# Rotated queries and keys laid out by halves of the positions, in scratch and in tiles, in an fp32 transformer block on one core

## The chip, the cores and the metric

The kernel runs on one core of one Trainium2 chip. The metric is the device time of one execution in microseconds. Before the change three executions took 2167.07, 2170.19 and 2180.64 us; their median, 2170.19 us, is the time that a change is measured against.

## The reference, cut to what matters

One block of a diffusion transformer in float32, with x of 4 batches x 1024 positions x 512, 16 heads of 32, and a feed-forward part of 2048:

```python
mod = (silu(c) @ wmod).reshape(4, 6, 1, 512)          # sa, ca, ga, sb, cb, gb
h = layernorm(x) * (1 + ca) + sa
q, k, v = split_heads(h @ Wq.T), split_heads(h @ Wk.T), split_heads(h @ Wv.T)
q, k = rope(q), rope(k)
scores = where(causal, q @ k.T / sqrt(32), -inf)
x = x + ga * ((softmax(scores) @ v) @ Wo.T)
h = layernorm(x) * (1 + cb) + sb
gate, up = split(h @ w_gate_up.T)
x = x + gb * ((silu(gate) * up) @ w_down.T)
```

## The kernel before, in words

Every fp32 product is made of three products of a high and a low part ("hi" and "lo"). The program is a row of blocks, one behind the other, each of which ends only when all its engines have come to its end: `project`, `attend`, `merge`, `mlp`. The change touches the first two and what they share.

**`project`** goes over 8 tiles of 512 positions. For each tile TensorE makes four pairs (n = 0 to 3: two pairs of q, two of k), each 128 partitions x 2 halves x 512; VectorE and GpSimd rotate them, ScalarE and GpSimd split them into `r_hi` and `r_lo` (`r_split`, L489 and L448), and SyncE stores the two parts into the scratch tensors `q_hi`, `q_lo`, `k_hi`, `k_lo` in HBM (`store_r`, L297): one transfer of 512 KB for each part, in runs of 2 KB. The buffers of pair n are those of pair n-2, so `r_split` on ScalarE waits on L492 until the stores of pair n-2 have landed.

**Staging** (`stage_terms`, L162): for each batch and each group of four heads (16 groups in all) twelve transfers of 256 KB bring the terms of q and k from the scratch into two operand tiles, `q` and `k`, of 98 partitions: three terms of 32 rows (hi, hi, lo for q; hi, lo, hi for k), each term in two transfers of 16 partitions, and two rows more (96 and 97). A tile's row is 4 heads x 1024 positions; before, a row of scratch is one head's 1024 positions, and so a transfer is 16 partitions x 4 runs of 4 KB. The tiles are named `top`, `second`, `third` and `attend_qs`/`attend_ks`, in turn for the four groups of a batch.

Three stagings stand in special places, since all are issued on SyncE's one queue in the order of the program:

- group 0 of batch 0 (`top`) is issued at the start of tile 6, ahead of that tile's stores of r (L316);
- group 1 (`second`) is issued in tile 7 ahead of the last pair's stores (L288); SyncE then waits on L321 for all stores of r to land before the block may end;
- groups 2 and 3 (`third`, `attend_qs`) are issued first thing in `attend` (L870), with the values of each group (512 KB, L828) between them.

From then on a group's tiles are refilled for the next batch one group after they were last read (L847).

**Row maxima** (`RowMaxima`): while the attention of one group runs, TensorE also makes the scores of the next group in 38 units (`products`, L107), VectorE takes their maxima (`reduce`, L125), TensorE transposes the 32 x 128 maxima (`turn`, L133), and VectorE writes their negatives as a hi and a lo part of 32 partitions x 128 (`negate`, L140). `store` (L154) sends each of the two as rows 96 and 97 of the next group's q tile: two transfers of 16 KB, on SyncE's queue for 15 groups and on ScalarE's for the first. TensorE's first scores of the next group (L891) wait on L888 until both have landed. Within a group the order on TensorE is fixed by a plan (`plan`, L736) that the change leaves alone.

Of the kernel before, what the change touches and what calls it, by code (L numbers as in the profile page):

```python
# [19 lines left out]
F32R = mybir.dt.float32r  # L20
# [4 lines left out]
P = 128  # L25
# [37 lines left out]
class RowMaxima:  # L63
# [10 lines left out]
    def __init__(self, nc, ctx):  # L74
        def sb(name, shape, dt=F32):
            return ctx.enter_context(nc.sbuf_tensor(f"top_{name}", shape, dt))

        def sem(name):
            return ctx.enter_context(nc.semaphore(f"top_{name}"))

        self.nc = nc

        with nc.sbuf_tensor("slots", [P, 4, KT, D], F32) as slots:
            self.slots = slots
        self.q, self.k = sb("q", [P, HG, S], F32R), sb("k", [P, HG, S], F32R)
# [3 lines left out]
        self.maxima = sb("maxima", [P, HG, self.QT])  # L89
# [6 lines left out]
        operands = [self.ROWS + 2, HG, S]  # L96
# [10 lines left out]
    def products(self, pe, b, g, n, score, q, k):  # L107

        nc = self.nc
        first, heads, t, e, keys = self.UNITS[n]  # L110
        banks = score.shape[1]
        slot = n % banks
        pe.wait_ge(self.unit_read, (b * NG + g) * self.NU + n + 1 + self.CR_UNIT - banks)
        for i in range(heads):
            at = i * keys
            last = nc.tensor.matmul(score[:, slot, at:at + keys], q[0:self.ROWS, first + i, t * P:(t + 1) * P],  # L116
                                    k[0:self.ROWS, first + i, e * TILE:e * TILE + keys], start=i == 0, stop=True,
                                    skip_group_check=i > 0)
        if self.diagonal(t, e):
            last_keys = score[:, slot, 0:heads * keys].rearrange("p (i k) -> p i k", k=keys)[:, :, keys - P:]  # L120
            mask = self.mask_r[:].rearrange("p (o k) -> p o k", o=1).broadcast_to([P, heads, P])
            last = nc.tensor.matmul(last_keys, self.ident_r[:], mask, start=False, stop=True, skip_group_check=True)  # L122
        last.then_inc(self.unit_done, 1)

    def reduce(self, dve, b, g, n, score):  # L125

        i, heads, t, e, keys = self.UNITS[n]
        to = self.maxima[:, i:i + heads, t] if self.diagonal(t, e) else self.first[:, i:i + heads, t - self.QT // 2]
        dve.wait_ge(self.unit_done, (b * NG + g) * self.NU + n + 1)
        scored = score[:, n % score.shape[1], 0:heads * keys].rearrange("p (i k) -> p i k", k=keys)  # L130
        self.nc.vector.reduce_max(to, scored, AX.X).then_inc(self.unit_read, 1)  # L131

    def turn(self, pe, b, g, score):  # L133

        gg, n = b * NG + g, len(self.UNITS)
        pe.wait_ge(self.merged, gg + 1)
        self.nc.tensor.transpose(score[0:HG * self.QT, n % score.shape[1], 0:P],
                                 self.maxima[:].rearrange("p i t -> p (i t)"), self.ident[:]).then_inc(self.unit_done, 1)

    def negate(self, dve, b, g, score):  # L140

        nc, gg, n = self.nc, b * NG + g, len(self.UNITS)
        half = self.maxima[:, :, self.QT // 2:]
# [4 lines left out]
        dve.wait_ge(self.m_stored, (gg + 1) * 2 * DMA)  # L148
        nc.vector.tensor_scalar(self.m_hi[:], turned, -1.0, None, ALU.mult).then_inc(self.m_hi_done, 1)
# [4 lines left out]
    def store(self, engine, b, g, q):  # L154

        engine.wait_ge(self.unit_read, (b * NG + g + 1) * self.NU + self.CR_UNIT)
        for n, m in enumerate((self.m_hi, self.m_lo)):
            engine.dma_start(raw(q[self.ROWS + n:self.ROWS + n + 1]).rearrange("r i (t q) -> r (i t) q", q=P),
                         raw(m[:])).then_inc(self.m_stored, DMA)


def stage_terms(sp, b, g, q, k, q_d, k_d, staged):  # L162

    for dst, src, order in ((q, q_d, (0, 0, 1)), (k, k_d, (0, 1, 0))):
        for term, part in enumerate(order):
            rows = src[part].rearrange("(b g a h i f) s -> b g h a f i s", b=B, g=2, a=2, h=2, i=HG)
            for a in range(2):
                at = term * DK + a * HALF
                sp.dma_start(raw(dst[at:at + HALF]), rows[b, g // 2, g % 2, a]).then_inc(staged, DMA)


def project(nc, top, x, wqkv, cT, wmod, cos, sin, ident_d, mask_d, q_d, k_d, v_d, gates, modc):
# [12 lines left out]
    with ExitStack() as ctx:  # L185
# [69 lines left out]
        def _(sp):  # L255
# [41 lines left out]
            def store_r(i, u, n):  # L297
# [16 lines left out]
            for i in range(2):  # L314
                sp.wait_ge(r_stored[i], 2 * DMA * (2 * 2 + 1))
# [3 lines left out]
            sp.wait_ge(top.m_stored, 2 * 2 * DMA)  # L319
            for i in range(2):  # L320
                sp.wait_ge(r_stored[i], 2 * DMA * (2 * NT + 1))  # L321

        @block.vector
        def _(dve):
# [3 lines left out]
            dve.sem_inc(top.unit_read, top.CR_UNIT)  # L328
            dve.sem_inc(top.m_stored, 2 * DMA)
            nc.vector.memset(eps[:], EPS)  # L330
# [41 lines left out]
            def tile(i, u, last=False, late=False):  # L372
# [6 lines left out]
                for n in range(4):  # L379
# [4 lines left out]
                    if late:  # L384
                        nc.vector.memset(raw(top.k[top.ROWS:top.ROWS + 2, n]), 1.0).then_inc(ones_set, 1)
                    if not last and n in (1, 2):
# [88 lines left out]
        def _(act):  # L475
# [3 lines left out]
            for i in range(2):  # L479
                act.sem_inc(r_stored[i], 2 * DMA)  # L480

# [190 lines left out]
class ForMerge:  # L672
# [4 lines left out]
    def __init__(self, nc, ctx, top):  # L677
        self.nc, self.ctx = nc, ctx
        operands = [top.ROWS + 2, HG, S]
        with nc.sbuf_tensor("place_of_second", [P, 2, HG, S], F32R), \  # L680
                nc.sbuf_tensor("third_q", operands, F32R) as third_q, nc.sbuf_tensor("third_k", operands, F32R) as third_k:
# [17 lines left out]
def attend(nc, top, to_come, x, woT, gates, q_d, k_d, v_d, ctx_d):  # L699
# [62 lines left out]
    with ExitStack() as ctx:  # L762
# [14 lines left out]
        SIDE |= {(3, LAST[0] + 1 + k): (2, k) for k in range(KT)}  # L777
        qs = to_come.used_q + [sb(f"qs{g}", [ROWS + 2, HG, S], F32R) for g in range(3, NG)]
        ks = to_come.used_k + [sb(f"ks{g}", [ROWS + 2, HG, S], F32R) for g in range(3, NG)]
        vs = [sb(f"vs{g}", [P, QT, HG * DK]) for g in range(NG)]  # L780
# [99 lines left out]
        def _(pe):  # L880
            pe.sem_inc(pv_done, CR_PV)

            def scores(b, g, s, i):
# [3 lines left out]
                if s == 0 and i == 0:  # L887
                    pe.wait_ge(top.m_stored, (gg + 2) * 2 * DMA)  # L888
# [78 lines left out]
        def _(dve):  # L967
# [32 lines left out]
            def group(b, g, first, last):  # L1000
# [3 lines left out]
                for n in range(len(UNITS)):  # L1004
# [4 lines left out]
                    if first and g + 2 < NG and n % 8 == 7:  # L1009
                        nc.vector.memset(raw(ks[g + 2][ROWS:ROWS + 2, n // 8]), 1.0).then_inc(ones_done, 1)  # L1010
                if not final:
# [941 lines left out]
def block_program(nc, x, wqT, wkT, wvT, woT, w_guT, w_downT, cT, wmod, cos, sin, ident, mask, out):  # L1953
    def scratch(name, shape):
        return nc.dram_tensor(name, shape, F32).ap()

    q_d = [scratch(f"q_{part}", [B * D, S]) for part in ("hi", "lo")]
    k_d = [scratch(f"k_{part}", [B * D, S]) for part in ("hi", "lo")]
    v_d = scratch("v", [B * 2 * S, D // 2])
# [49 lines left out]
```

## Time and profile before

| | |
|---|---|
| median of three executions | 2170.19 us |
| the profiled execution's own time | 2173.55 us |
| its span, first to last instruction | 2171.8 us |
| TensorE busy | 2026.6 us (93%) |
| VectorE, GpSimd, ScalarE busy | 1284.9, 1070.4, 904.0 us |
| DMA of SyncE's queue | 231.37 MB, 44.3% of 16 engines' span |

The profile is of one execution. Its numbered parts give the busy time of each engine, the span in 40 slices of 54.3 us, the DMA queues, the chain that ended last, the costliest instructions and the DMA issues with the median time from issue to landing. Of the trace behind it four views are used: who waited for whom; the busy time, granted clock and DMA rate of chosen stretches; the instructions in order of time; and the DMA issues of a stretch with their times to landing. In these, "L891" is line 891 of the kernel, and "PEld" is TensorE's weight load, which runs beside its matmuls.

### The profile page before, as it was taken

How to read it: one execution, taken by the hardware profiler on the slowest of the kernel's cores; microseconds unless marked ns; L12 is line 12 of the kernel's file. 1: busy time of each engine (PE TensorE's matmuls, PEld its weight loads, DVE VectorE, ACT ScalarE, POOL GpSimd, SP SyncE). 2: the span in 40 equal slices, each digit the busy share in tenths (PEclk: the TensorE clock that was granted, in tenths of full speed). 3: DMA queues.
4: the chain of work that ended last, by engine and by line, in shares of the span. 5: the costliest groups of instructions: out<-in, count | busy, mean ns of one | idle time of the engine just before them, and what ended most of it. 6: DMA issues, size and time to landing. Idle time of an engine off the chain costs nothing. (4 is left out here: it accounts for less than half of the span.)

```text
span 2171.8 us, 32012 instructions
## 1 busy us (share of the span) xinstructions
PE 2026.6 (93%) x10676; PEld 1480.3 (68%) x10676; DVE 1284.9 (59%) x1963; ACT 904.0 (42%) x1706; POOL 1070.4 (49%) x759
## 2 busy tenths in 40 slices
PE   6999986699999999999886999999999999999998
PEld 5888864355554555554765887878887887878876
DVE  7675654577777777774886555545554555445532
ACT  2222212355555565564113444345442454334522
POOL 4565542244443343445675455554375545654434
PEclk9999997899999999999998999999999999999999
DMA  7545549876776786612772212322123211422113
GB/s 280 194 167 193 141 150 170 123 113 103 109 111 102 111 111 101 117 50 79 239 273 97 73 49 73 112 75 67 54 88 107 77 52 52 133 68 73 39 39 107
DMA packets 178891, 242.83 MB, mean 112 GB/s; under 512 B 10256, under 2 KB 101680, under 8 KB 177712
## 3 DMA queue, kind: packets, MB, share of 16 engines
q1 hardware_dynamic: 172304, 231.37, 44.3%
q10 hardware_dynamic: 6432, 9.47, 1.3%
q8 instruction: 87, 1.43, 0.3%
q14 instruction: 68, 0.56, 0.1%
HBM read 164.77 MB, written 75.51 MB: 111 GB/s over the span
## 5 line engine op out<-in xcount | busy, mean ns | idle before, releaser
L1048 ACT ACTIVATE attend_probs<-attend_trans 128x512 f32<-128x512 f32 (+3 forms) x768 | 336.3, 493 | 287.2 <-PE attend_trans L891 284.2
L131 DVE TENSOR_REDUCE top_maxima<-attend_score 128x1 f32<-128x384 f32 (+3 forms) x330 | 196.6, 633 | 110.1 <-PE attend_score L122 110.0
L1090 POOL TENSOR_SCALAR_AFFINE_SELECT attend_probs<-attend_probs 128x512 f32<-128x512 f32 x128 | 81.5, 637 | 297.5 <-ACT attend_probs L1048 297.5
L131 DVE TENSOR_REDUCE top_first<-attend_score 128x1 f32<-128x512 f32 x240 | 155.4, 685 | 34.4 <-PE attend_score L116 33.9
L907 PE MATMUL attend_acc<-attend_probs,attend_vs 128*32 128x512 f32 (+3 forms) x1536 | 164.3, 500 | 1.1 <-POOL attend_probs L1090 0.7
L1642 PE MATMUL mlp_banks<-feed_rows_h,feed_w1h 128*128 128x512 f32 x448 | 141.3, 397 | 18.3 <-ACT mlp_hidden L1651 13.9
L1642 PE MATMUL mlp_banks<-feed_rows_h,feed_w0h 128*128 128x512 f32 x448 | 141.1, 397 | 14.8 <-issue 10.9
L1547 POOL TENSOR_TENSOR feed_w0l<-mlp_sums,feed_w0h 128x768 fp32r<-128x768 f32 (+1 forms) x62 | 80.1, 1292 | 132.1 <-ACT feed_w0h L1541 132.1
L1547 POOL TENSOR_TENSOR feed_w1l<-mlp_sums,feed_w1h 128x768 fp32r<-128x768 f32 (+1 forms) x62 | 80.2, 1293 | 131.4 <-ACT feed_w1h L1541 131.4
L1642 PE MATMUL mlp_banks<-feed_rows_l,feed_w1h 128*128 128x512 f32 x448 | 140.3, 395 | 0.0
L1642 PE MATMUL mlp_banks<-feed_rows_h,feed_w1l 128*128 128x512 f32 x448 | 140.2, 394 | 0.0
L1642 PE MATMUL mlp_banks<-feed_rows_l,feed_w0h 128*128 128x512 f32 x448 | 139.9, 394 | 0.0
L1642 PE MATMUL mlp_banks<-feed_rows_h,feed_w0l 128*128 128x512 f32 x448 | 139.6, 393 | 0.0
L1863 DVE TENSOR_TENSOR mlp_third<-mlp_banks,mlp_third 128x512 f32<-128x512 f32 x64 | 44.3, 692 | 156.3 <-ACT mlp_third L1651 156.3
L1791 ACT ACTIVATE mlp_hidden<-mlp_hidden 128x512 f32<-128x512 f32 x64 | 40.6, 634 | 221.6 <-DVE mlp_hidden L1859 221.6
L1111 POOL TENSOR_TENSOR top_v_out<-attend_probs 128x2048 f32<-128x2048 f32 x16 | 73.5, 4594 | 95.0 <-ACT attend_probs L1048 95.0
L1923 POOL TENSOR_TENSOR mlp_wd1l<-mlp_wd_raw,mlp_wd1h 128x512 fp32r<-128x512 f32 x32 | 59.7, 1864 | 110.0 <-ACT mlp_wd1h L1819 110.0
L1642 PEld LDWEIGHTS mlp_banks<-feed_rows_h,feed_w1h 128*128 128x128 f32 x448 | 84.6, 191 | 38.1 <-issue 16.4
L1766 PE MATMUL mlp_banks<-mlp_wd1h,mlp_hid1h 128*128 128x512 f32 x256 | 102.1, 399 | 8.8 <-POOL mlp_wd1l L1923 8.8
L1642 PEld LDWEIGHTS mlp_banks<-feed_rows_h,feed_w0h 128*128 128x128 f32 x448 | 86.0, 193 | 33.6 <-issue 15.4
L451 POOL TENSOR_TENSOR project_r_lo<-project_r,project_r_hi 128x1024 fp32r<-128x1024 f32 x32 | 77.0, 2405 | 51.1 <-ACT project_r_hi L493 51.1
L1766 PE MATMUL mlp_banks<-mlp_wd1l,mlp_hid1h 128*128 128x512 f32 x256 | 101.7, 397 | 0.0
(224 smaller groups left out, 5092.3 us busy)
## 6 DMA issues: line engine op xcount, KB each, us to landing
feed_raw<-w_guT SPq DMA_DIRECT2D x62, 512.0 KB, 4.4
mlp_wd_raw<-w_downT SPq DMA_DIRECT2D x64, 256.0 KB, 2.7
project_xt<-x SPq DMA_DIRECT2D x8, 1024.0 KB, 6.2
q_hi<-project_r_hi SPq DMA_DIRECT2D x16, 512.0 KB, 2.8
q_lo<-project_r_lo SPq DMA_DIRECT2D x16, 512.0 KB, 3.7
k_hi<-project_r_hi SPq DMA_DIRECT2D x16, 512.0 KB, 2.8
k_lo<-project_r_lo SPq DMA_DIRECT2D x16, 512.0 KB, 3.7
v<-top_v_out SPq DMA_DIRECT2D x32, 256.0 KB, 3.8
```

Of the source, the lines that this page charges most:

```text
L131: self.nc.vector.reduce_max(to, scored, AX.X).then_inc(self.unit_read, 1)
L451: nc.gpsimd.tensor_tensor(r_lo[n % 2][:], r[n % 2][:], raw(r_hi[n % 2][:]), ALU.subtract).then_inc(r_lo_done, 1)
L907: last = nc.tensor.matmul(acc[i * DK:(i + 1) * DK, 0, off:], vs[g][:, j, i * DK:(i + 1) * DK], probs[s % BUFS][:, i, off:], start=j == 0, ...
L1048: nc.scalar.activation(probs[s % BUFS][:, i, off:], trans[:, (s * HG + i) % RING, off:], ACT.Exp, scale=SCALE).then_inc(exp_done, 1)
L1090: nc.gpsimd.affine_select(block_, block_, [[0, HG], [1, P]], ALU.is_ge, 0.0, base=0, channel_multiplier=-1).then_inc(masked, 1)
L1111: nc.gpsimd.tensor_tensor(total[:], so_far[:], probs[s % BUFS][:], ALU.add).then_inc(added, 1)
L1547: self.nc.gpsimd.tensor_tensor(lo, source, raw(hi), ALU.subtract).then_inc(self.w_lo_done, 1)
L1642: last = self.nc.tensor.matmul(banks[:, j % 2 * 3 + bank], self.w[j % 2][ws][:, w_at, k], self.rows[hs][:, rows_at, k], start=which in (1, ...
L1766: last = nc.tensor.matmul(banks[:, s], hid_s[j % 2][hs][:, s // SUB, s % SUB * P:(s % SUB + 1) * P], wd[j % 2][ws][:], start=j == 0 and on ...
L1791: nc.scalar.activation(hidden[:, j, 0], hidden[:, j, 0], ACT.Silu).then_inc(silu1_done, 1)
L1863: nc.vector.tensor_tensor(third[:, j % 2], banks[:, j % 2 * 3 + 2], third[:, j % 2], ALU.add).then_inc(up2, 1)
L1923: nc.gpsimd.tensor_tensor(wd[j % 2][1][:], wd_raw[j % 2][:], raw(wd[j % 2][0][:]), ALU.subtract).then_inc(wd_lo_done, 1)
```

## The change

The scratch tensors of q and k get a row for every (batch, half of the heads, half of the dimension, pair, frequency), which holds first the four heads' positions 0 to 511 and then their positions 512 to 1023. The operand tiles, and the maxima, get the same order: half, head, position. The weights' columns and the cosine and sine tables are put into the matching order on the host. A transfer of staging is then 16 partitions x one run of 16 KB. What a store of r writes is no longer one pattern for both halves `a`, so each store becomes two of 256 KB (64 stores of the projection become 128), and the two stores of the negated maxima become four of 8 KB, one for each half of the positions. The semaphore counts follow.

```diff
-        self.q, self.k = sb("q", [P, HG, S], F32R), sb("k", [P, HG, S], F32R)
+        self.q, self.k = sb("q", [P, 2, HG, TILE], F32R), sb("k", [P, 2, HG, TILE], F32R)
...
-            last = nc.tensor.matmul(score[:, slot, at:at + keys], q[0:self.ROWS, first + i, t * P:(t + 1) * P],
-                                    k[0:self.ROWS, first + i, e * TILE:e * TILE + keys], start=i == 0, stop=True,
+            last = nc.tensor.matmul(score[:, slot, at:at + keys], q[0:self.ROWS, t // SUB, first + i, t % SUB * P:(t % SUB + 1) * P],
+                                    k[0:self.ROWS, e, first + i, 0:keys], start=i == 0, stop=True,
...
         engine.wait_ge(self.unit_read, (b * NG + g + 1) * self.NU + self.CR_UNIT)
         for n, m in enumerate((self.m_hi, self.m_lo)):
-            engine.dma_start(raw(q[self.ROWS + n:self.ROWS + n + 1]).rearrange("r i (t q) -> r (i t) q", q=P),
-                         raw(m[:])).then_inc(self.m_stored, DMA)
+            for half in range(2):
+                to = raw(q[self.ROWS + n:self.ROWS + n + 1, half]).rearrange("r i (t q) -> r (i t) q", q=P)
+                rows = slice(half * HG * self.QT // 2, (half + 1) * HG * self.QT // 2)
+                engine.dma_start(to, raw(m[rows])).then_inc(self.m_stored, DMA)
...
-            rows = src[part].rearrange("(b g a h i f) s -> b g h a f i s", b=B, g=2, a=2, h=2, i=HG)
+            rows = src[part].rearrange("(b g a h f) c -> b g h a f c", b=B, g=2, a=2, h=2)
             for a in range(2):
                 at = term * DK + a * HALF
-                sp.dma_start(raw(dst[at:at + HALF]), rows[b, g // 2, g % 2, a]).then_inc(staged, DMA)
+                sp.dma_start(raw(dst[at:at + HALF]).rearrange("f u i s -> f (u i s)"), rows[b, g // 2, g % 2, a]).then_inc(staged, DMA)
...
                 for part, src in enumerate((r_hi[n % 2], r_lo[n % 2])):
-                    to = dst[part].rearrange("(b g a p) (u s) -> b u g p a s", b=B, g=2, a=2, u=2)
-                    sp.dma_start(to[i, u, n % 2], raw(src[:])).then_inc(r_stored[n % 2], DMA)
+                    to = dst[part].rearrange("(b g a x) (u i s) -> b u g a x i s", b=B, g=2, a=2, u=2, i=HG)
+                    for a in range(2):
+                        sp.dma_start(to[i, u, n % 2, a], raw(src[:, a])).then_inc(r_stored[n % 2], DMA)
...
-                act.wait_ge(r_stored[n % 2], (t * 2 + n // 2 + 1) * 2 * DMA)
+                act.wait_ge(r_stored[n % 2], (t * 2 + n // 2 + 1) * 4 * DMA)
...
-                nc.tensor.matmul(trans[:, (s * HG + i) % RING, off:], ks[g][:, i, j * P:(j + 1) * P],
-                                 qs[g][:, i, c * TILE + off:(c + 1) * TILE], start=True, stop=True).then_inc(trans_done, 1)
+                nc.tensor.matmul(trans[:, (s * HG + i) % RING, off:], ks[g][:, j // SUB, i, j % SUB * P:(j % SUB + 1) * P],
+                                 qs[g][:, c, i, off:], start=True, stop=True).then_inc(trans_done, 1)
...
-    q_d = [scratch(f"q_{part}", [B * D, S]) for part in ("hi", "lo")]
+    q_d = [scratch(f"q_{part}", [B * D // HG, HG * S]) for part in ("hi", "lo")]
...
-        return np.asarray(w).reshape(2, H // 2, HALF, 2, D).transpose(4, 0, 3, 1, 2).reshape(D, D)
+        return np.asarray(w).reshape(2, 2, HG, HALF, 2, D).transpose(5, 0, 4, 1, 3, 2).reshape(D, D)
```

The first place is SyncE's queue at the start of tile 6, where the staging of `top` stands ahead of the stores of pairs 0 and 1 of q. The sizes are those of the destination; x4 is four in a row. Before:

```order
L169 DMA top_q<-q_hi 16x4x1024 x4
L169 DMA top_q<-q_lo 16x4x1024 x2
L169 DMA top_k<-k_hi 16x4x1024 x2
L169 DMA top_k<-k_lo 16x4x1024 x2
L169 DMA top_k<-k_hi 16x4x1024 x2
L303 DMA q_hi<-project_r_hi 128x2x512
L303 DMA q_lo<-project_r_lo 128x2x512
```

With the change (its lines are numbered three or four higher there):

```order
L172 DMA top_q<-q_hi 16x4096 x4
L172 DMA top_q<-q_lo 16x4096 x2
L172 DMA top_k<-k_hi 16x4096 x2
L172 DMA top_k<-k_lo 16x4096 x2
L172 DMA top_k<-k_hi 16x4096 x2
L307 DMA q_hi<-project_r_hi 32x4x512 x2
L307 DMA q_lo<-project_r_lo 32x4x512 x2
```

The twelve transfers of staging keep their number, size and place; each row of 16 partitions is now one run. The stores behind them are twice as many. The staging of `second` and the last stores of k stand to each other in the same way.

The second place is SyncE's queue in `attend`, where the first negated maxima (of `second`) stand behind the values of group 3 and ahead of the next staging. Before:

```order
L828 DMA attend_vs<-v 128x8x128
L158 DMA second_q<-top_hi 1x32x128
L158 DMA second_q<-top_lo 1x32x128
L169 DMA top_q<-q_hi 16x4x1024 x4
```

With the change:

```order
L832 DMA attend_vs<-v 128x8x128
L162 DMA second_q<-top_hi 1x16x128 x2
L162 DMA second_q<-top_lo 1x16x128 x2
L172 DMA top_q<-q_hi 16x4096 x4
```

The place is the same, and four transfers of half the size stand where two stood; the same is so for all 15 groups on this queue, and on ScalarE's queue for the first.

## Rows read from the trace of the kernel before

**Rows 1.** The page: busy us of each engine (share of the span), instructions.

```profile
PE 2026.6 (93%) x10676; PEld 1480.3 (68%) x10676; DVE 1284.9 (59%) x1963; ACT 904.0 (42%) x1706; POOL 1070.4 (49%) x759
```

**Rows 2.** The page: busy tenths of the 16 DMA engines in 40 slices.

```profile
DMA  7545549876776786612772212322123211422113
```

**Rows 3.** Waits, 250 to 320 us: engine and line, for what, us, times, longest.

```profile
ACT project_r_hi L493 <- DMA q_lo<-project_r_lo: 10.8, 1, 10.8
...
PE v_ps L583 <- ACT top_v_out L500: 6.7, 1, 6.7
```

**Rows 4.** Order of time, TensorE after three stalls: start, us, instruction, idle before.

```profile
283.51 2.08 PE L583 MATMUL v_ps<-project_wvh,project_h0h 128*128 128x512 f32 x4 [6.69 <-ACT top_v_out L500]
...
288.78 1.10 PE L583 MATMUL v_ps<-project_wvh,project_h0h 128*128 128x512 f32 x4
...
360.62 2.69 PE L891 MATMUL attend_trans<-top_q,top_k 98*128 98x512 f32 x5 [19.54 <-DVE attend_ones L970]
...
419.17 1.22 PE L891 MATMUL attend_trans<-second_q,second_k 98*128 98x512 f32 x2 [16.31 <-DMA second_q<-top_lo]
```

**Rows 5.** Waits, whole span, SyncE's queue.

```profile
SPq L321 <- DMA k_lo<-project_r_lo: 9.0, 1, 9.0
```

**Rows 6.** Stretches, first stagings: busy us by engine, granted clock, DMA share, GB/s.

```profile
255.00:278.00 23.00, 21.82 (x103) 17.57 (x101) 17.49 (x25) 4.64 (x6) 12.41 (x8) 1.00 1.04 134
...
332.00:356.00 24.00, 9.09 (x41) 6.79 (x39) 5.14 (x10) 3.17 (x5) 5.05 (x2) 0.74 1.04 114
356.00:359.00 3.00, 0.00 (x0) 0.00 (x0) 0.00 (x0) 0.00 (x0) 0.00 (x0) 0.50 1.02 344
359.00:362.00 3.00, 1.38 (x3) 0.83 (x3) 0.09 (x1) 0.51 (x2) 0.00 (x0) 0.50 1.07 366
366.00:392.00 26.00, 24.74 (x163) 13.89 (x166) 20.75 (x34) 13.20 (x29) 10.72 (x5) 0.98 1.04 123
...
404.00:416.00 12.00, 0.00 (x0) 0.00 (x0) 0.70 (x1) 0.00 (x0) 1.29 (x2) 0.53 1.05 157
```

**Rows 7.** Stretches, later stagings, the same columns.

```profile
588.00:606.00 18.00, 18.00 (x131) 9.87 (x129) 14.50 (x25) 9.12 (x22) 6.05 (x5) 1.00 1.04 147
...
828.00:851.00 23.00, 23.00 (x158) 13.01 (x155) 17.95 (x32) 12.31 (x26) 11.50 (x5) 1.00 1.04 118
...
891.00:894.00 3.00, 3.00 (x23) 1.64 (x26) 2.56 (x5) 1.78 (x5) 0.64 (x1) 1.00 1.04 300
```

**Rows 8.** Order of time: a store of r (SyncE's queue), ScalarE's last copy.

```profile
261.73 0.41 SPq L303 DMA_DIRECT2D q_hi<-project_r_hi  x1
...
341.68 0.58 ACT L500 ACTIVATE top_v_out<-v_ps 128x512 f32<-128x512 f32 x1
```

**Rows 9.** Order of time, SyncE's queue: stores of negated maxima.

```profile
460.45 0.51 SPq L158 DMA_DIRECT2D third_q<-top_hi  x1
461.00 0.59 SPq L158 DMA_DIRECT2D third_q<-top_lo  x1
...
499.66 0.53 SPq L158 DMA_DIRECT2D attend_qs<-top_hi  x1
...
538.93 0.51 SPq L158 DMA_DIRECT2D top_q<-top_hi  x1
...
578.74 0.52 SPq L158 DMA_DIRECT2D second_q<-top_hi  x1
...
895.86 0.51 SPq L158 DMA_DIRECT2D second_q<-top_hi  x1
```

**Rows 10.** Order of time, TensorE: first scores of a group, two of them.

```profile
463.75 0.19 PEld L891 LDWEIGHTS attend_trans<-third_q,third_k 98*128 98x128 f32 x1
...
542.90 0.30 PEld L891 LDWEIGHTS attend_trans<-top_q,top_k 98*128 98x128 f32 x2 [0.58 <-DMA top_q<-top_lo]
```

**Rows 11.** DMA issues at 460 and at 539 us: KB, us to landing.

```profile
third_q<-top_lo SPq DMA_DIRECT2D x1, 16.0 KB, 2.2
...
top_q<-top_lo SPq DMA_DIRECT2D x1, 16.0 KB, 3.4
```

More of the change, by code:

```diff
@@ L88, in __init__ @@
         self.mask_r = sb("mask_r", [P, P], F32R)
-        self.maxima = sb("maxima", [P, HG, self.QT])
+        self.maxima = sb("maxima", [P, 2, HG, self.QT // 2])
         self.first = sb("first", [P, HG, self.QT // 2])
@@ L94, in __init__ @@
         self.V_STORED = 4 * DMA * (NT + 1)
-        operands = [self.ROWS + 2, HG, S]
+        operands = [self.ROWS + 2, 2, HG, TILE]
         with nc.sbuf_tensor("second_q", operands, F32R) as self.second_q, nc.sbuf_tensor("second_k", operands, F32R) as self.second_k:
@@ L127, in reduce @@
         i, heads, t, e, keys = self.UNITS[n]
-        to = self.maxima[:, i:i + heads, t] if self.diagonal(t, e) else self.first[:, i:i + heads, t - self.QT // 2]
+        half, t_in = divmod(t, self.QT // 2)
+        to = self.maxima[:, half, i:i + heads, t_in] if self.diagonal(t, e) else self.first[:, i:i + heads, t_in]
         dve.wait_ge(self.unit_done, (b * NG + g) * self.NU + n + 1)
@@ L137, in turn @@
         self.nc.tensor.transpose(score[0:HG * self.QT, n % score.shape[1], 0:P],
-                                 self.maxima[:].rearrange("p i t -> p (i t)"), self.ident[:]).then_inc(self.unit_done, 1)
+                                 self.maxima[:].rearrange("p u i t -> p (u i t)"), self.ident[:]).then_inc(self.unit_done, 1)
     def negate(self, dve, b, g, score):
         nc, gg, n = self.nc, b * NG + g, len(self.UNITS)
-        half = self.maxima[:, :, self.QT // 2:]
+        half = self.maxima[:, 1]
         turned = score[0:HG * self.QT, n % score.shape[1], 0:P]
@@ L147, in negate @@
         dve.wait_ge(self.unit_done, (gg + 1) * self.NU)
-        dve.wait_ge(self.m_stored, (gg + 1) * 2 * DMA)
+        dve.wait_ge(self.m_stored, (gg + 1) * 4 * DMA)
         nc.vector.tensor_scalar(self.m_hi[:], turned, -1.0, None, ALU.mult).then_inc(self.m_hi_done, 1)
@@ L314, in _ @@
             for i in range(2):
-                sp.wait_ge(r_stored[i], 2 * DMA * (2 * 2 + 1))
+                sp.wait_ge(r_stored[i], 4 * DMA * (2 * 2 + 1))
             stage_terms(sp, 0, 0, top.q, top.k, q_d, k_d, staged)
@@ L318, in _ @@
                 tile(NT // 2 - 1, u, True)
-            sp.wait_ge(top.m_stored, 2 * 2 * DMA)
+            sp.wait_ge(top.m_stored, 2 * 4 * DMA)
             for i in range(2):
-                sp.wait_ge(r_stored[i], 2 * DMA * (2 * NT + 1))
+                sp.wait_ge(r_stored[i], 4 * DMA * (2 * NT + 1))
         @block.vector
@@ L328, in _ @@
             dve.sem_inc(top.unit_read, top.CR_UNIT)
-            dve.sem_inc(top.m_stored, 2 * DMA)
+            dve.sem_inc(top.m_stored, 4 * DMA)
             nc.vector.memset(eps[:], EPS)
@@ L384, in tile @@
                     if late:
-                        nc.vector.memset(raw(top.k[top.ROWS:top.ROWS + 2, n]), 1.0).then_inc(ones_set, 1)
+                        nc.vector.memset(raw(top.k[top.ROWS:top.ROWS + 2, n // 2, n % 2 * 2:n % 2 * 2 + 2]), 1.0).then_inc(ones_set, 1)
                     if not last and n in (1, 2):
@@ L479, in _ @@
             for i in range(2):
-                act.sem_inc(r_stored[i], 2 * DMA)
+                act.sem_inc(r_stored[i], 4 * DMA)
             def split(i, u, some):
@@ L678, in __init__ @@
         self.nc, self.ctx = nc, ctx
-        operands = [top.ROWS + 2, HG, S]
-        with nc.sbuf_tensor("place_of_second", [P, 2, HG, S], F32R), \
+        operands = [top.ROWS + 2, 2, HG, TILE]
+        with nc.sbuf_tensor("place_of_second", [P, 2, 2, HG, TILE], F32R), \
                 nc.sbuf_tensor("third_q", operands, F32R) as third_q, nc.sbuf_tensor("third_k", operands, F32R) as third_k:
@@ L777, in attend @@
         SIDE |= {(3, LAST[0] + 1 + k): (2, k) for k in range(KT)}
-        qs = to_come.used_q + [sb(f"qs{g}", [ROWS + 2, HG, S], F32R) for g in range(3, NG)]
-        ks = to_come.used_k + [sb(f"ks{g}", [ROWS + 2, HG, S], F32R) for g in range(3, NG)]
+        qs = to_come.used_q + [sb(f"qs{g}", [ROWS + 2, 2, HG, TILE], F32R) for g in range(3, NG)]
+        ks = to_come.used_k + [sb(f"ks{g}", [ROWS + 2, 2, HG, TILE], F32R) for g in range(3, NG)]
         vs = [sb(f"vs{g}", [P, QT, HG * DK]) for g in range(NG)]
@@ L887, in scores @@
                 if s == 0 and i == 0:
-                    pe.wait_ge(top.m_stored, (gg + 2) * 2 * DMA)
+                    pe.wait_ge(top.m_stored, (gg + 2) * 4 * DMA)
                     pe.wait_ge(ones_done, max(1, 1 + (g - 1) * HG))
                 pe.wait_ge(exp_done, (gg * NS + s) * HG + i + 1)
-                nc.tensor.matmul(trans[:, (s * HG + i) % RING, off:], ks[g][:, i, j * P:(j + 1) * P],
-                                 qs[g][:, i, c * TILE + off:(c + 1) * TILE], start=True, stop=True).then_inc(trans_done, 1)
+                nc.tensor.matmul(trans[:, (s * HG + i) % RING, off:], ks[g][:, j // SUB, i, j % SUB * P:(j % SUB + 1) * P],
+                                 qs[g][:, c, i, off:], start=True, stop=True).then_inc(trans_done, 1)
             def values(b, g, s):
@@ L1955, in scratch @@
         return nc.dram_tensor(name, shape, F32).ap()
-    q_d = [scratch(f"q_{part}", [B * D, S]) for part in ("hi", "lo")]
-    k_d = [scratch(f"k_{part}", [B * D, S]) for part in ("hi", "lo")]
+    q_d = [scratch(f"q_{part}", [B * D // HG, HG * S]) for part in ("hi", "lo")]
+    k_d = [scratch(f"k_{part}", [B * D // HG, HG * S]) for part in ("hi", "lo")]
     v_d = scratch("v", [B * 2 * S, D // 2])
@@ L1997 @@
         "cT": np.asarray(L0_c).T, "wmod": np.asarray(L0_wmod),
-        "cos": np.tile(np.cos(angle).T, (P // HALF, 1)), "sin": np.tile(np.sin(angle).T, (P // HALF, 1)),
+        "cos": np.tile(np.repeat(np.cos(angle).T, HG, axis=0), (2, 1)), "sin": np.tile(np.repeat(np.sin(angle).T, HG, axis=0), (2, 1)),
         "ident": np.eye(P, dtype=np.float32),
```

2 lines of the change are left out of this document (1 added, 1 removed).

## The prediction

> **What bounds the kernel now.** The busy times come first: TensorE has work in 93% of the span [rows 1], so a change to transfers pays only where TensorE waits for one. The DMA row shows where that can be [rows 2]: the engines are six to nine tenths busy in the eleven slices from 326 to 923 us, which are the attention and the step into it, and again in two slices from 1032, where q and k play no part. So I looked for waits of TensorE that end with a transfer, and found three long ones, each behind a staging.
>
> - **A, 276.8 to 283.5 us:** TensorE stands 6.7 us for ScalarE's copy of v_ps, and ScalarE stands 10.8 us for the store of q_lo [rows 3]. That store was issued right after its twin at 261.7 [rows 8], into a queue that already held the staging of `top`, 12 x 262,144 B = 3.15 MB, which ran at 134 GB/s [rows 6]. Afterwards four matmuls take 2.08 us where they take 1.10 later [rows 4]: the three such quads between these two rows cost about 2.5 us more.
> - **B, 341 to 360.6:** TensorE stands 19.5 us [rows 4], because `project` can't end before SyncE has seen k_lo land [rows 5]; that store is behind the staging of `second`, which ran at 114 GB/s until 356 [rows 6].
> - **C, 402.9 to 419.2:** TensorE stands 16.3 us for the negated maxima of `second` [rows 4], queued behind the stagings of `third` (123 GB/s) and `attend_qs` (157, values among it) [rows 6].
>
> From then on stagings run at 118 to 147 GB/s [rows 7] beside a TensorE that is busy throughout, and hold nothing up. What decides there is another chain: VectorE's negated maxima, their stores, TensorE's first scores of the next group.
>
> **What sets a staging's pace.** If it were the runs, 16 KB in place of 4 KB would help. The rows speak against that: right behind the stagings come transfers with runs of 2 KB (the stores of k), 1 KB and 512 B (v, attend_vs), and they move 344 and 366 GB/s [rows 6], three times as much with shorter runs. What a staging has alone is that its tile side is 16 partitions; the others have 128. The change leaves that as it is.
>
> The Trainium skill, "SBUF — State Buffer", section "Door 1: The DMA port swizzle", has a rule that speaks against the change: bandwidth goes by how many of the 16 SBUF ports the partitions reach, and 16 partitions reach 4, for about 109 GB/s at most (104 measured). By it a staging takes an estimated 28.9 us whatever its runs; A, B and C together would then grow by an estimated 17 us, and the sum below would come to about 2197. The trace agrees in kind (114 GB/s is close) and not as a ceiling (134 and 147 exceed it).
>
> **The change part by part.**
>
> 1. *Twelve transfers of staging, one run per partition.* Bytes, partitions, number and place in the queue stay. I take the same pace as now: 0. The bounds are the paces that the same bytes had in these rows, between 114 and 147. At 147 a staging takes 21.4 us: A has 23.5 now (3.15 MB at 134), so -2.1; B 27.6, so -6.2; C's `third` 25.6, so -4.2; its last is about as fast already. Together -12.5. At 118, A +3.2, C +1.1 and about +5 for the last, B -0.9: together +8.4. No stall vanishes at either end.
> 2. *Stores of r: two for one.* 64 more issues of about 0.41 us each on SyncE [rows 8], 26 us of a queue that otherwise waits for GpSimd. A pair's last issue comes 0.9 us later, and the buffer's next user comes a pair and more later. In A and B the stores stand behind a staging, so issue time is hidden, and the bytes are the same: 0. The new pattern steps over 32 rows of scratch x 4; if it spread its reads over half as many ports, the 1.05 MB behind the staging at 344 GB/s [rows 6] would take 3 us more at each of two places. Range 0 to +6, taken at 0, since source tile and 2 KB runs are those of this row.
> 3. *Stores of the negated maxima: four for two.* This is the term that counts. In the clean case the second store is issued 0.55 us after the first [rows 9] and lands 2.2 us after its issue [rows 11], at 463.20; TensorE's first scores load their weights at 463.75 [rows 10]. The spare time is 0.55 us. Two more issues at 0.55 us put the last one 1.10 us later. A store of 8 KB has the same fixed part, and I count nothing off its landing. So TensorE waits 0.55 us. Of 14 groups ten are like this. In four the second store landed 2.7 to 3.4 us after its issue [rows 11], and nothing was spare: at 542.90 TensorE already waited 0.58 [rows 10]. There the whole 1.0 to 1.1 is added. Sum: 10 x 0.55 + 4 x 1.0 = **+9.5 us**. That such a wait is passed on shows in the period: 499.66 - 460.45 = 39.21 without it, 578.74 - 538.93 = 39.81 in the group that held the wait [rows 9]. Lower bound: three steps of 0.41 us, the issue of a store of r [rows 8], put the last one 0.68 later, and the waits are 0.13 and 0.68: +4.0. Upper: all 14 like the worst, 1.1 each: +15.4. The fifteenth group on SyncE is C, where the queue decides; on ScalarE two more issues (about 1.2 us) end before 345, under B.
> 4. *Order of halves in tiles, maxima and tables.* The same matmuls, reductions and memsets with other strides: 0, both ways.
>
> **The sum.** The profiled execution took 2173.55 us, 3.4 over the median of the three. 2173.55 + 0 + 0 + 9.5 = 2183; on the median, 2170.2 + 9.5 = **2180 us**, +0.4%. The lowest ends give 2170.2 + 4.0 - 12.5 = 2162, the highest 2170.2 + 15.4 + 8.4 + 6 = 2200.
>
> **The rivals.**
>
> - *The runs do set the pace, and the stalls go.* At 366 GB/s, the pace of 128 partitions, a staging takes 8.6 us. Then A goes (6.7 + 2.5), C goes (16.3 and some 3 of low clock after it), and in B the stores of k have landed by about 342, when ScalarE's last copy ends [rows 8]; TensorE starts near 344 in place of 360.6 (16.6, and about 3 of low clock). That is -48, with part 3 -38.5: 2132. It decides from the point where a staging takes under 17 us or so. For it: all three stalls stand behind transfers in runs of 4 KB, and no row shows 16 partitions in longer runs. Against: the faster transfers have shorter runs.
> - *Longer runs make it worse, and staging reaches the next group's maxima.* One mechanism: now the slowest later staging (118 GB/s, 26.7 us) clears the queue by about 894 [rows 7], and the next maxima are issued at 895.86 [rows 9], 1.9 us later. A staging of over 28.6 us (under 110 GB/s) takes that away, and each further us is then a wait of TensorE in the 12 groups that stage. At 105 GB/s: 30.0 us, so 1.4 x 12 = 17, and in A, B and C 6.5 + 2.4 + 4.4 + about 9.6 = 23; with part 3 +49, 2220. For it: some stagings (114, 118) are already near, and one long run per engine leaves fewer breaks in which engines fall out of step. Against: 147 with the same partitions shows that the pace need not be that low.
> - *The maxima's stores cost nothing.* If the four issues take little more than the two, or a smaller store lands 0.5 us sooner, part 3 is about +2 and the time is 2172, with part 1's range 2160 to 2180. For it: the issues of the maxima (0.51, 0.59) are longer than those of r (0.41), which may be due to their shape. Against: no store in rows 9 is issued faster than 0.51.
>
> That the change doesn't do what it says is excluded: the order of the instructions shows 16x4096 in the staging.
>
> **How the numbers follow.** A measurement of this kernel can tell about 1% from no change, which is 21.7 us. Forecast (2162 to 2200, most of it under 2192): 0.56. Maxima cost nothing: 0.15. Stalls go: 0.13. Worse: 0.16. Faster by over 1% (under 2148.5): the third of these, and a little for part of such a gain, 0.14. Slower by over 1% (over 2191.9): the last and the top of the forecast, 0.19. Within: 0.67. The range leaves out the fast rival and the upper half of the slow one, 0.13 + 0.07: 2155 to 2205. The likeliest case's own is 2162 to 2200.
>
> **What the profile after would show.** Part 1: the rate in 332 to 356 still between 110 and 150 GB/s, TensorE's waits of about 6.7, 19.5 and 16.3 us still there. If they are gone, the staging step was wrong, and the first rival holds. Part 3: a wait of L891's successor for the last of the maxima's stores in nearly every group, 0.5 to 1.1 us, and group periods of 39.8 and more in place of 39.2. If the waits aren't there, the four issues or the landing were mis-sized. Part 2: DMA rate right behind the staging still near 344; 200 or so would be the half of the ports. The second rival would show as landings of the maxima over 4 us, group after group.

## The result and the profile after

| | before | after |
|---|---|---|
| median of nine executions each, same chip | 2175.04 us | 2185.78 us |
| lowest and highest | 2167.07, 2181.76 | 2176.97, 2192.04 |
| span of the profiled execution | 2171.8 us | 2183.4 us |

The ratio is 1.0057, with a 95% interval of 1.0034 to 1.0080: slower by 12.4 us (7 to 17), which is under the 1% that was called no change. (The two medians of the table lie 10.7 us apart, inside that interval.) The prediction was 2180 us with a range of 2155 to 2205, that is 9.5 us over the median of three executions known then. In the changed kernel the staging stands at L172, the stores of the maxima at L162, the first scores at L895 (L891 before), the projection of v at L587 (L583).

**The stagings and their stalls.** Stretches of the profile after, columns as in [rows 6]: from to, length, busy us of PE, PEld, DVE, ACT, POOL with instructions, granted clock, DMA share, GB/s.

```profile
255.00:278.00 23.00, 22.51 (x106) 18.14 (x104) 18.14 (x26) 4.62 (x6) 12.41 (x8) 1.00 1.00 136
278.00:282.00 4.00, 0.00 (x0) 0.00 (x0) 0.00 (x0) 0.00 (x0) 0.00 (x0) 0.76 1.00 366
332.00:356.00 24.00, 10.02 (x45) 7.53 (x43) 5.89 (x11) 3.17 (x5) 5.11 (x2) 0.77 0.98 124
356.00:359.00 3.00, 0.00 (x0) 0.00 (x0) 0.00 (x0) 0.00 (x0) 0.00 (x0) 0.50 1.07 389
369.00:394.00 25.00, 23.73 (x155) 12.86 (x154) 20.99 (x33) 12.69 (x27) 10.44 (x4) 1.00 1.05 143
836.00:858.00 22.00, 22.00 (x151) 12.17 (x150) 17.44 (x30) 12.30 (x26) 11.07 (x5) 1.00 0.99 121
```

With runs of 16 KB a staging moves 121 to 143 GB/s, where it moved 114 to 147 with runs of 4 KB [rows 6, 7]; these rates count every transfer of a stretch, and the 143 has values (attend_vs) among it. The transfers behind a staging, in runs of 2 KB and less, still move 366 and 389. TensorE's three stalls are still there (order of time, TensorE: start, us, instruction, idle before it and who ended it):

```profile
283.90 0.80 PE L587 MATMUL v_ps<-project_wvh,project_h0h 128*128 128x512 f32 x1 [6.39 <-ACT top_v_out L504]
...
359.24 2.69 PE L895 MATMUL attend_trans<-top_q,top_k 98*128 98x512 f32 x5 [17.22 <-DVE attend_ones L974]
...
415.84 1.22 PE L895 MATMUL attend_trans<-second_q,second_k 98*128 98x512 f32 x2 [13.05 <-DMA second_q<-top_lo]
```

A, B and C last 6.4, 17.2 and 13.1 us in place of 6.7, 19.5 and 16.3 [rows 4]. At the first store of the maxima below the profiled execution after is thus 4.3 us ahead (456.19 against 460.45 [rows 9]). In the attention it loses 12.5 us, and at the last such store it is 8.2 behind. The other 3.4 of the difference in span come later, nearly all in `merge` and `mlp`, which the change doesn't touch; that is less than executions of one kernel differ by.

**The stores of the maxima.** SyncE's queue in order of time, two stores in a row:

```profile
456.19 1.14 SPq L162 DMA_DIRECT2D third_q<-top_hi  x2
457.38 1.22 SPq L162 DMA_DIRECT2D third_q<-top_lo  x2
495.60 1.14 SPq L162 DMA_DIRECT2D attend_qs<-top_hi  x2
...
535.06 1.14 SPq L162 DMA_DIRECT2D top_q<-top_hi  x2
...
575.19 1.16 SPq L162 DMA_DIRECT2D second_q<-top_hi  x2
...
614.81 1.70 SPq L162 DMA_DIRECT2D third_q<-top_hi  x2
616.55 1.23 SPq L162 DMA_DIRECT2D third_q<-top_lo  x2
657.21 1.15 SPq L162 DMA_DIRECT2D attend_qs<-top_hi  x2
```

TensorE's first scores behind the first and the fifth of these groups:

```profile
459.92 0.19 PEld L895 LDWEIGHTS attend_trans<-third_q,third_k 98*128 98x128 f32 x1 [0.35 <-DMA third_q<-top_lo]
459.92 0.50 PE L895 MATMUL attend_trans<-third_q,third_k 98*128 98x512 f32 x1 [0.21 <-DMA third_q<-top_lo]
...
619.89 0.72 PE L895 MATMUL attend_trans<-third_q,third_k 98*128 98x512 f32 x2 [1.66 <-DMA third_q<-top_lo]
```

In the plain group the weight load stands 0.35 us for the last store and TensorE 0.21; in the other, where the first pair took 1.70 us to issue in place of 1.14, TensorE stands 1.66. Waits of this kind between 420 and 1000 us, after (engine and line, for what, us in total, times, longest):

```profile
PE attend_trans L895 <- DMA third_q<-top_lo: 3.6, 4, 1.7
PE attend_trans L895 <- DMA top_q<-top_lo: 1.6, 2, 0.8
PEld attend_trans L895 <- DMA top_q<-top_lo: 0.9, 1, 0.9
...
```

TensorE's own waits for these make 5.8 us in 9 places (0.4 in two and 0.2 in one are left out above); before there was one, of 0.4, where the weight load waited 0.6 [rows 10]. Of the rest of the loss, a part is seen behind the long ones. Stretches after the wait that ended at 619.89:

```profile
620.00:622.00 2.00, 2.00 (x12) 0.64 (x12) 0.02 (x1) 1.36 (x3) 1.28 (x1) 0.85 0.00 0
622.00:624.00 2.00, 2.00 (x17) 0.78 (x20) 0.00 (x0) 0.81 (x2) 0.64 (x1) 0.50 0.00 0
624.00:626.00 2.00, 2.00 (x20) 1.38 (x13) 0.07 (x1) 1.10 (x3) 0.00 (x0) 0.80 0.00 0
```

TensorE goes on at 619.89 at full clock. If the clock has only its two levels in a stretch, 0.85 and 0.80 at the ends say that it was 0.50 (1.2 GHz) from about 621.4 to 624.8. Eight matmuls on the row sums take 1.93 us in it, where eight of the same size take 1.06 in the plain group:

```profile
457.12 1.06 PE L927 MATMUL attend_acc<-attend_probs,attend_ones 128*32 128x512 f32 x8
...
622.48 1.93 PE L927 MATMUL attend_acc<-top_v_out,attend_ones 128*32 128x512 f32 x8
```

**The 12.5 us add up from the periods**, from one group's first store to the next one's. After, the rows above give 39.41, 39.46, 40.13, 39.62, and 42.40 for the group with the long wait; before, the same five are 39.21, 39.27, 39.81 [rows 9], 39.24 and 39.27. Over the 13 periods in which both kernels can be compared the sum is 12.5 us: in ten of them 0.2 to 0.4 each, together 3.0; in three (from 614.8, 696.8 and 782.3) 3.1, 3.5 and 2.9, together 9.5. The second of the three holds the step to the next batch, where TensorE pauses in both kernels; after, a wait of 0.8 us for the last store comes ahead of it, and the clock is low behind the pause, where before it was 1.00:

```profile
708.00:710.00 2.00, 2.00 (x10) 1.90 (x9) 0.68 (x1) 0.85 (x2) 0.00 (x0) 0.50 1.00 123
```

How much of this second 3.5 us belongs to the stores is not shown. The period with the pause differs between profiles whatever the stores do: 41.6 to 45.0 us in the six with two stores, 42.5 to 46.0 in the three with four. The one of 45.0 is run 3's below, with no wait of TensorE for a store there, and half clock behind the pause all the same:

```profile
709.00:711.00 2.00, 2.00 (x9) 2.00 (x9) 1.45 (x3) 0.98 (x2) 0.00 (x0) 0.50 1.07 137
```

So 9.0 of the 12.5 us lie in the twelve other periods, each of which agrees within 0.9 us over the six profiles with two stores. That the 12.5 of one profile come so near to the 12.4 above is in part chance.

### The profile page after: what moved, and what is told of

Its sections match the earlier page's. It is cut to its first block and busy times, and to the rows that moved or that the text cites. A ratio compares the mean times of both kernels' runs of the same rounds, so it can differ in the third digit from the quotient of the medians.

```text
span 2183.4 us, 32172 instructions
## 1 busy us (share of the span) xinstructions
PE 2033.7 (93%) x10676; PEld 1484.4 (68%) x10676; DVE 1282.8 (59%) x1963; ACT 903.5 (41%) x1706; POOL 1069.3 (49%) x759
## 5 line engine op out<-in xcount | busy, mean ns | idle before, releaser
L1646 PEld LDWEIGHTS mlp_banks<-feed_rows_h,feed_w0h 128*128 128x128 f32 x448 | 85.5, 191 | 33.5 <-issue 15.4
L1770 PE MATMUL mlp_banks<-mlp_wd1h,mlp_hid1l 128*128 128x512 f32 x256 | 102.2, 399 | 0.0
```

The lines of the kernel that those rows point to most:

```text
L1646: last = self.nc.tensor.matmul(banks[:, j % 2 * 3 + bank], self.w[j % 2][ws][:, w_at, k], self.rows[hs][:, rows_at, k], start=which in (1, ...
L1770: last = nc.tensor.matmul(banks[:, s], hid_s[j % 2][hs][:, s // SUB, s % SUB * P:(s % SUB + 1) * P], wd[j % 2][ws][:], start=j == 0 and on ...
```

## The experiments

The theory from the prediction: only the four stores of the maxima cost anything; the layout and its longer runs are neutral, since the number of partitions sets the pace of a staging; the doubled stores of r are hidden. The rivals put the loss on the layout or on the stores of r. The cuts of code show the lines that matter; the semaphore counts that follow from them, and in run 5 the two stores of the maxima and the order of the stores of r, are left out.

**1. The change, with two stores of the maxima.** The rows 96 and 97 of a tile take all 4096 elements in one run, so two stores suffice in the new layout too.

```diff
-            for half in range(2):
-                to = raw(q[self.ROWS + n:self.ROWS + n + 1, half]).rearrange("r i (t q) -> r (i t) q", q=P)
-                rows = slice(half * HG * self.QT // 2, (half + 1) * HG * self.QT // 2)
-                engine.dma_start(to, raw(m[rows])).then_inc(self.m_stored, DMA)
+            to = raw(q[self.ROWS + n:self.ROWS + n + 1]).rearrange("r u i (t q) -> r (u i t) q", q=P)
+            engine.dma_start(to, raw(m[:])).then_inc(self.m_stored, DMA)
```

> The changed kernel with the two stores of negated maxima of the kernel before (two of 16 KB for each group; in the new layout the row of a tile is still one piece). Theory (the doubled maxima stores cost the time, the runs of staging and the stores of r nothing): the first scores of the 14 groups wait no more than before (about 0.5 us in all), the landings of the maxima come 2.7 us after the first issue again, and the time falls by 9 to 13 us against the changed kernel, to a ratio of 0.996 to 1.001 to the kernel before. Rival (the doubled stores of r or the long runs cost it): still 1.004 to 1.008.

Measured: 2171.56 us, 0.9996 of before (0.9981 to 1.0011). The loss is gone, and with it the waits but for these (420 to 1000 us):

```profile
PEld attend_trans L893 <- DMA top_q<-top_lo: 0.5, 1, 0.5
PE attend_trans L893 <- DMA top_q<-top_lo: 0.4, 1, 0.4
PE attend_trans L893 <- DMA third_q<-top_lo: 0.3, 1, 0.3
```

The rest of the change, longer runs and doubled stores of r among it, is worth nothing either way, within 0.2%. Stagings here still move what they moved before:

```profile
332.00:356.00 24.00, 11.10 (x50) 8.41 (x48) 6.68 (x13) 4.26 (x7) 5.91 (x2) 0.79 1.00 119
```

**2. The kernel before, with four stores of the maxima.** The same part alone, in the old layout.

```diff
-            engine.dma_start(raw(q[self.ROWS + n:self.ROWS + n + 1]).rearrange("r i (t q) -> r (i t) q", q=P),
-                         raw(m[:])).then_inc(self.m_stored, DMA)
+            for half in range(2):
+                heads = slice(half * HG // 2, (half + 1) * HG // 2)
+                rows = slice(half * HG * self.QT // 2, (half + 1) * HG * self.QT // 2)
+                engine.dma_start(raw(q[self.ROWS + n:self.ROWS + n + 1, heads]).rearrange("r i (t q) -> r (i t) q", q=P),
+                                 raw(m[rows])).then_inc(self.m_stored, DMA)
```

> The kernel before with that one part of the change: four stores of 8 KB for the negated maxima in place of two of 16 KB, layout and runs of 4 KB as before. Theory: waits of 0.3 to 1.6 us at the first scores of 14 groups, 9 to 13 us in all, ratio 1.004 to 1.007. Rival (they are hidden; the cost is in staging or in the stores of r): 0.999 to 1.001 and no such waits.

Measured: 2185.12 us, 1.0061 (1.0037 to 1.0085). Alone it costs what the whole change costs. Its waits in the same stretch:

```profile
PE attend_trans L894 <- DMA third_q<-top_lo: 3.9, 4, 1.7
...
```

The profiled execution is the fastest of the eight (2172.31 us): its 13 periods are 8.2 us longer together than those of before, but its stall C is 9 us shorter (last section). Taken away in run 1 and added in run 2, this one part accounts for the loss in both directions.

**3. The kernel before, with the stores of r split.**

```diff
-                    sp.dma_start(to[i, u, n % 2], raw(src[:])).then_inc(r_stored[n % 2], DMA)
+                    for a in range(2):
+                        sp.dma_start(to[i, u, n % 2, :, a], raw(src[:, a])).then_inc(r_stored[n % 2], DMA)
```

> The kernel before with that one part of the change: each store of r in two of 256 KB, one for each half of the dimension, layout as before. Theory: hidden, ratio 0.999 to 1.001; the stretch right behind the staging of `second` still moves at 330 to 400 GB/s. Rival (128 stores in place of 64 hold up SyncE's queue or ScalarE's next split): waits of ScalarE's split for q_lo or k_lo in the loop over tiles and a ratio of 1.003 or more.

Measured: 2170.81 us, 0.9987 (0.9971 to 1.0003): no cost. That fits what part 2 argued, that SyncE's queue has the time for more issues. Each store here writes 128 x 512 of scratch; those of the change, 32 x 4 x 512, are in run 1.

**4. The kernel before, staging on 32 partitions.** This tests what sets a staging's pace. The scratch rows of the two halves of the dimension alternate, so a term's 32 rows come in one transfer; runs stay at 4 KB.

```diff
-            rows = src[part].rearrange("(b g a h i f) s -> b g h a f i s", b=B, g=2, a=2, h=2, i=HG)
-            for a in range(2):
-                at = term * DK + a * HALF
-                sp.dma_start(raw(dst[at:at + HALF]), rows[b, g // 2, g % 2, a]).then_inc(staged, DMA)
+            rows = src[part].rearrange("(b g h i e) s -> b g h e i s", b=B, g=2, h=2, i=HG)
+            at = term * DK
+            sp.dma_start(raw(dst[at:at + DK]), rows[b, g // 2, g % 2]).then_inc(staged, DMA)
...
-                    to = dst[part].rearrange("(b g a p) (u s) -> b u g p a s", b=B, g=2, a=2, u=2)
+                    to = dst[part].rearrange("(b g p a) (u s) -> b u g p a s", b=B, g=2, a=2, u=2)
```

> The kernel before with its runs of 4 KB, but six transfers of staging of 512 KB on 32 partitions in place of twelve of 256 KB on 16 (in scratch the two halves of the dimension alternate row by row, so that 32 rows of the tile are 32 rows of scratch). Theory (the number of partitions sets the pace): 200 to 270 GB/s in place of 114 to 147, a staging in 12 to 16 us; the stalls of 6.7 and 16.3 us are gone and that of 19.5 us falls to 6 to 9; 30 to 43 us less, ratio 0.980 to 0.986. Rival (runs or packets of 4 KB set the pace, 0.5 us for each): still 115 to 150 GB/s, three stalls as before, ratio 0.998 to 1.002.

Measured: 2136.92 us, 0.9834 (0.9816 to 0.9853), and its runs lie within 2.1 us of each other. Run again beside the next two:

> The same kernel as in the run with 32 partitions (runs of 4 KB, six staging transfers of 512 KB), as the measure for the two that follow. Every theory: 0.980 to 0.986 of the time before, about 2137 us, stagings of 15 to 18 us, no stalls B and C.

Measured: 2138.23 us, 0.9848 (0.9822 to 0.9875). Stretches of this profile, in the stagings of `top` and `third` and in a late one:

```profile
257.00:269.00 12.00, 12.00 (x62) 9.96 (x61) 9.63 (x15) 3.36 (x4) 9.55 (x7) 1.00 1.04 218
...
347.00:360.00 13.00, 12.61 (x86) 6.49 (x84) 9.08 (x16) 4.61 (x13) 1.91 (x3) 0.93 1.03 216
830.00:842.00 12.00, 12.00 (x91) 6.75 (x88) 9.96 (x18) 4.66 (x12) 2.53 (x3) 1.00 1.04 209
```

The same bytes in the same runs move at 209 to 218 GB/s in place of 114 to 147 [rows 6, 7]. The edit also makes six transfers of 512 KB out of twelve of 256 KB. That their number or size set the pace is spoken against by the profile after: behind the staging of `top` the stores of r, also of 256 KB each there, move 366 GB/s (278 to 282 us). TensorE has no wait in A and none in C, and in B one of 8 us, which ends 20 us earlier than before [rows 4]:

```profile
340.61 2.69 PE L890 MATMUL attend_trans<-top_q,top_k 98*128 98x512 f32 x5 [7.95 <-DVE attend_ones L969]
```

That is what the first rival of the prediction expected of longer runs; it comes with more partitions. The Trainium skill, "SBUF — State Buffer", section "Door 1: The DMA port swizzle", gives 8 ports and about 218 GB/s for 32 partitions from 0, as against 4 and 109 for 16; the trace agrees for 32 (218 at most), and for 16 the stretches show more than that (114 to 147, every transfer in them counted).

**5. The same with runs of 16 KB.** The change's layout, two stores of the maxima, and the rows of the halves alternating.

```diff
-            rows = src[part].rearrange("(b g a h f) c -> b g h a f c", b=B, g=2, a=2, h=2)
-            for a in range(2):
-                at = term * DK + a * HALF
-                sp.dma_start(raw(dst[at:at + HALF]).rearrange("f u i s -> f (u i s)"), rows[b, g // 2, g % 2, a]).then_inc(staged, DMA)
+            rows = src[part].rearrange("(b g h e) c -> b g h e c", b=B, g=2, h=2)
+            at = term * DK
+            sp.dma_start(raw(dst[at:at + DK]).rearrange("e u i s -> e (u i s)"), rows[b, g // 2, g % 2]).then_inc(staged, DMA)
```

> The change's layout by halves of the positions, with two stores of the maxima and with staging on 32 partitions: six transfers of 512 KB, one run of 16 KB per partition; the stores of r stay doubled. Theory (the number of partitions sets the pace of a staging, not its runs): the same as with 32 partitions and runs of 4 KB, stagings of 15 to 18 us, 0.980 to 0.986 of the time before, within 4 us of the run beside it. Rival 1 (long runs do help, once the partitions are not the limit): stagings under 13 us, and since the stalls are gone already at most a few us more off, 0.978 to 0.981. Rival 2 (long runs hurt there, each engine being held by one run of 16 KB): stagings of 20 us and more, stall B back by 5 us or more, 0.986 and above.

Measured: 2135.49 us, 0.9836 (0.9808 to 0.9863), 2.7 us from the run beside it, with intervals that overlap for the most part. Its stretches at the same places:

```profile
257.00:269.00 12.00, 12.00 (x62) 9.97 (x61) 9.63 (x15) 3.37 (x4) 9.56 (x7) 1.00 1.01 213
...
828.00:840.00 12.00, 12.00 (x89) 6.74 (x88) 9.86 (x18) 4.92 (x12) 2.53 (x3) 1.00 0.98 205
```

Run length makes no difference to the pace at 32 partitions either, and in the time 2.7 us (0.1%) are too little to tell from none with five executions each. Both versions beat the kernel before, by about 1.5%, and the changed one, by about 2%.

**6. Staging on 32 partitions, four stores of the maxima.** The edit of run 2 on run 4's kernel, to see whether the price of the stores hangs on long stagings.

> Staging on 32 partitions with runs of 4 KB as in the first of these three, and the maxima sent by four stores of 8 KB in place of two. In the profile of 32 partitions the stores of the maxima land 2.2 us after their issue in nearly every group, and TensorE waits for them 0.2 us in one group of 14; delayed landings, which in the kernel before made four groups late, are gone. Theory (the price is the wait past the spare time of about 0.3 to 0.5 us in each group, and what delayed landings add): 14 groups x 0.25 to 0.55 = 3.5 to 8 us over the run with two stores, 0.985 to 0.987 of the time before. Rival (the price belongs to the four stores themselves, whatever else moves): 11 to 13 us over it, as in the kernel before and after, 0.9885 to 0.9895. Second rival (the four stores only hurt behind long stagings): 0 to 2 us, as with two stores.

Measured: 2148.56 us, 0.9889 (0.9863 to 0.9914), 10.3 us over the run with two. The median lies **above my expectation of 3.5 to 8 us**; the ratio is in the first rival's range, and the 10.3 us just under its 11. The interval still holds my 0.987, so the time alone doesn't decide; the profile shows that the premise was wrong: late stores do not go away with fast stagings. With two stores they are hidden, with four not. SyncE's queue at one such place, first with two stores, and TensorE behind it:

```profile
579.30 0.52 SPq L158 DMA_DIRECT2D third_q<-top_hi  x1
579.86 1.45 SPq L158 DMA_DIRECT2D third_q<-top_lo  x1
618.80 0.52 SPq L158 DMA_DIRECT2D attend_qs<-top_hi  x1
```

```profile
583.03 0.73 PE L890 MATMUL attend_trans<-third_q,third_k 98*128 98x512 f32 x2 [0.31 <-ACT attend_probs L1047]
```

and with four:

```profile
579.56 2.07 SPq L161 DMA_DIRECT2D third_q<-top_hi  x2
581.67 1.22 SPq L161 DMA_DIRECT2D third_q<-top_lo  x2
623.85 1.16 SPq L161 DMA_DIRECT2D attend_qs<-top_hi  x2
```

```profile
585.01 1.21 PE L893 MATMUL attend_trans<-third_q,third_k 98*128 98x512 f32 x2 [2.03 <-DMA third_q<-top_lo]
```

The stretches behind that wait:

```profile
586.00:588.00 2.00, 2.00 (x11) 0.70 (x10) 0.00 (x0) 0.92 (x3) 0.21 (x1) 0.50 0.00 0
588.00:590.00 2.00, 2.00 (x17) 0.79 (x20) 0.00 (x0) 1.08 (x2) 0.63 (x1) 0.50 0.00 0
```

In both, one issue of the four or two is held up by almost a microsecond. With two stores the spare time takes most of it, and TensorE waits 0.31 us for something else. With four, TensorE stands 2.03 us, and the clock is 0.50 in all of the next 4 us and more. This period is 44.29 us with four stores and 39.50 with two (579.56 to 623.85, 579.30 to 618.80). By their periods three such groups of this run hold 10 us together, 2.3 of them in the period with the pause, which differs anyway; and the profiled execution is the slowest of the six (2155.78 us).

## Why the prediction came out as it did

- **Part 1, the pace of the stagings (0; -12.5 to +8.4): held.** The pace stayed at 121 to 143 GB/s, the stalls stayed. In the one profiled execution they were 6 us shorter together, inside the bounds; run 1, with 0.9996, shows no lasting gain. Runs 4 and 5 show the reason given: twice the partitions give 1.6 to 1.8 times the pace (134 to 218, 123 to 216, 118 to 209 GB/s), four times the run length nothing, at 16 partitions and at 32.
- **Part 2, the stores of r (0; 0 to +6): held,** shown by run 1, which keeps the changed stores, by run 3, and by the 366 and 389 GB/s behind the stagings, where half the ports would have shown as 200.
- **Part 3, the stores of the maxima (+9.5; 4.0 to 15.4): the right cause, and about the right sum by luck, from two terms that were both mis-sized, in opposite directions.** The ten plain groups were put at 0.55 each, 5.5 together; the nine of them that have a period here cost 0.3 on average, 2.7 together. The failed step is "I count nothing off its landing": a store of 8 KB lands 1.9 us after its issue (below), one of 16 KB took 2.2 [rows 11]. The spare time was also counted up to the weight load, and not all of its wait is passed on: in the plain group above it stands 0.35 us, TensorE 0.21, and the period grows by 0.20. So the periods of "39.8 and more" in nearly every group were too long: plain ones are 39.4 to 39.6. The four late groups were put at 1.0 each; two of them cost 3.1 and 2.9, one 0.3, and the fourth, with the pause, 3.5, of which the share of the stores is open. The failed step there is that a wait was counted at its own length, though low clock behind A was already in the sum of the first rival: in the two, some microseconds at half clock come behind waits of 1.66 and 1.51 us.
- **The sum of 2197 by the page of the Trainium skill ("SBUF — State Buffer", section "Door 1: The DMA port swizzle"):** it took stagings at 109 GB/s. The trace after has 121 to 143, and the estimated 17 us did not come.
- **The rivals.** The stalls did not go; the late stagings did not reach the next maxima; and the four stores do cost, as runs 1 and 2 show.

The landings, from the DMA issues of the plain group at 456 us and of the late one at 614.7 (KB, median us to landing; of a queue: packets, MB, share of 16 engines):

```profile
third_q<-top_hi SPq DMA_DIRECT2D x2, 8.0 KB, 1.8
third_q<-top_lo SPq DMA_DIRECT2D x1, 8.0 KB, 1.9
...
q8 instruction: 1, 0.02, 1.8%
...
third_q<-top_hi SPq DMA_DIRECT2D x2, 8.0 KB, 2.4
third_q<-top_lo SPq DMA_DIRECT2D x2, 8.0 KB, 2.2
```

## What to carry to other kernels

Before a layout is changed for longer runs, compare transfers in the trace that differ in run length and in partitions: here 2 KB runs on 128 partitions moved 344 GB/s and 4 KB runs on 16 moved 114 [rows 6], and that pointed to the partitions. Count the small stores that such a layout adds where someone waits for the last of them: four of 8 KB for two of 16 KB cost 0.6% here, 128 stores in place of 64 elsewhere nothing. And a short wait of TensorE is not priced at its length, if low clock follows it.

## What the runs showed of the hardware that was not expected

- **Half clock behind short waits.** After a wait of 1.66 us (to 619.89, in the changed kernel) the granted clock falls to 0.50 about 1.5 us after work has begun again and stays there for 3.4 us; after one of 2.03 us (to 585.01, in run 6) it is low at once and past 590. By the periods the first of these groups loses 3.1 us in all, the second 4.8. Low clock does not follow every such wait: in run 2's profile TensorE stands 1.69 us, the clock then stays at 1.00, and the period is longer by 1.6, the wait alone:

```profile
616.02 0.73 PE L894 MATMUL attend_trans<-third_q,third_k 98*128 98x512 f32 x2 [1.69 <-DMA third_q<-top_lo]
```

The pause between two batches is followed by low clock in most of the profiles with two stores and not in run 2's with four; what decides it isn't settled.
- **Late stores stand beside an instruction transfer.** In the profiles of before, after and run 4's repeat, each of the nine maxima issues that took over 0.9 us between 420 and 1000 us began within 0.8 us of a 16 KB transfer of the instruction queue (the row "q8 instruction" above; the plain group has none). Not every such transfer lengthens an issue: one at 658.0 in the repeat fell on two issues of 0.51 and 0.70 us. That it is the cause was not tested and stays open.
- **Spread.** With stagings on 32 partitions and two stores the executions of one call lie within 2 to 6 us, those of before within 13 to 16. The stalls behind stagings on 16 partitions are one place where executions differ: C was 16.3 and 13.1 us in the profiles above, and in run 2's, which has the layout of before:

```profile
410.22 1.22 PE L894 MATMUL attend_trans<-second_q,second_k 98*128 98x512 f32 x2 [7.11 <-DMA second_q<-top_lo]
```
